# Decoder layer on one core: the bias of the feed-forward part added by TensorE, GELU read from PSUM, and the last pair's sums and the tail's queues in another order

## What was changed

- The scaled sum of the first product is no longer formed on VectorE. TensorE adds to the open accumulation a third product: the inverse of the token's scale (a row of 128 tokens, in an upper, a lower and again an upper part) times b1 (upper, upper, lower part), both in fp32r with three rows. ScalarE's GELU then reads PSUM and multiplies by the token's scale.
- For this the token scales get four more small VectorE operations, the parts are turned by TensorE and copied by ScalarE, and b1 is split once, with one small DMA.
- The last pair's denominators go the way of all others (two adds and a fold on VectorE, then two ones matmuls) in place of eight ones matmuls.
- The transposes and copies of the second weight (`ff_weights(2)`, `(3)`) leave the attention loop for the tail.
- The queues of all four compute engines are reordered in the tail; `y3_bn` is folded into `y3_step`.

```diff
@@ ScalarE
+            def inverse_scales(b, bank):
+                act.wait_ge(inv_pe, b + 1)
+                act.wait_ge(bias_step, 2)
+                act.activation(turned_scales[:, b], ps[0:3, bank], ACT.Copy).then_inc(inv_done, 1)
...
-                if g in (13, 14) and step >= 2:
-                    ff_weights(2 * (g - 13) + step - 2)
+                if g == 13 and step >= 2:
+                    ff_weights(step - 2)
...
-            exps(LAST - 2)
+            exps(LAST - 2, (0,))
             whole_tokens(0)
-            exps(LAST - 1, (0,))
+            exps(LAST - 2, (1,))
+            exps(LAST - 1)
             inverse(GROUPS - 2)
-            exps(LAST - 1, (1,))
+            inverse_scales(0, 7)
+            exps(LAST)
             result_upper(GROUPS - 2)
-            exps(LAST)
             inverse(GROUPS - 1)
-            result_upper(GROUPS - 1)
 
             tables(GELU_SET)
 
             def hidden(i):
                 j = i % SETS
-                act.wait_ge(h_pre, i + 1)
-                act.activation(hid[:, j], hid[:, j], ACT.Gelu).then_inc(h_done, 1)
+                a = TILE_BANKS[j]
+                act.wait_ge(h_pe, i + 1)
+                act.activation(hid[:, j].rearrange("p (a f) -> p a f", f=S), ps[:, a:a + 2], ACT.Gelu, scale=f_deq[:, i:i + 1]).then_inc(h_done, 1)
...
             hidden(0)
             hidden_squares(0)
+            result_upper(GROUPS - 1)
+            attended(1, 0, 7)
+            attended(1, 1, 4)
             hidden(1)
             hidden_squares(1)
-            attended(1, 0, 7)
-            attended(1, 1, 4)
+            hidden(2)
+            ff_weights(2)
+            hidden_squares(2)
             rounded(0)
-            rounded(1)
-            hidden(2)
-            transposed(0)
-            hidden_squares(2)
             token_norms(range(4, 7))
             squares(range(4, 6))
             token_norms(range(7, 8))
             squares(range(6, 8))
+            rounded(1)
+            transposed(0)
+            ff_weights(3)
             transposed(1)
+            token_rounded(range(4, 8))
+            inverse_scales(1, 4)
             rounded(2)
             hidden(3)
-            token_rounded(range(4, 8))
+            whole_tokens(1)
             hidden_squares(3)
-            whole_tokens(1)
             transposed(2)
-            rounded(3)
             hidden(4)
             hidden_squares(4)
+            rounded(3)
+            rounded(4)
+            hidden(5)
             transposed(3)
-            hidden(5)
-            rounded(4)
             hidden_squares(5)
             transposed(4)
+            rounded(5)
             hidden(6)
             hidden_squares(6)
-            rounded(5)
@@ VectorE
+                dve.reciprocal(f_inv[:, cols], f_deq[:, cols]).then_inc(f_scale, 1)
+                dve.wait_ge(f_scale, scaled + 7)
+                dve.tensor_copy(f_parts[:, cols, 0].bitcast(F32R), f_inv[:, cols]).then_inc(f_scale, 1)
+                dve.tensor_copy(f_parts[:, cols, 2].bitcast(F32R), f_inv[:, cols]).then_inc(f_scale, 1)
+                dve.wait_ge(f_scale, scaled + 8)
+                dve.tensor_tensor(f_parts[:, cols, 1].bitcast(F32R), f_inv[:, cols], f_parts[:, cols, 0], ALU.subtract).then_inc(f_scale, 1)
...
+            output_base(0)
             clip(LAST - 2)
+            bias_lower()
             add(LAST - 2)
+            clip(LAST - 1)
             norm(GROUPS - 2)
-            clip(LAST - 1)
+            clip(LAST)
+            add(LAST - 1)
+            add(LAST)
+            fold(GROUPS - 1)
             result_lower(GROUPS - 2)
-            add(LAST - 1)
-            clip(LAST)
-            output_base(0)
-            norm(GROUPS - 1)
-
-            def hidden(i):
-                j = i % SETS
-                a = TILE_BANKS[j]
-                dve.wait_ge(h_pe, i + 1)
-                dve.scalar_tensor_tensor(out=hid[:, j].rearrange("p (a f) -> p a f", f=S), in0=ps[:, a:a + 2], scalar=f_deq[:, i:i + 1],
-                                         in1=b1_sb, op0=ALU.mult, op1=ALU.add).then_inc(h_pre, 1)
+            norm_inverse(GROUPS - 1)
+            norm_result(GROUPS - 1)
...
@@ TensorE
                 for f in range(2):
                     for k in range(DK):
-                        mm = pe.matmul(ps[:, a + f], xq_t[:, i, k], w1_t[:, k, S * f:S * (f + 1)],
-                                       start=k == 0, stop=k == DK - 1)
+                        pe.matmul(ps[:, a + f], xq_t[:, i, k], w1_t[:, k, S * f:S * (f + 1)], start=k == 0, stop=False)
+                for f in range(2):
+                    inv = turned_scales[:, i // BT, (i % BT) * P:(i % BT + 1) * P]
+                    mm = pe.matmul(ps[:, a + f], inv, b1_rows[:, f], start=False, stop=True)
                 mm.then_inc(h_pe, 1)
+
+            def inverse_scales(b, bank):
+                pe.wait_ge(f_scale, 10 * (b + 1))
+                for i in range(BT):
+                    mm = pe.transpose(ps[0:3, bank, i * P:(i + 1) * P], f_parts[:, BT * b + i], ident[:])
+                mm.then_inc(inv_pe, 1)
...
-            scores(LAST - 2)
-            pe.wait_ge(wqt_done, 4)
+            scores(LAST - 2, (0,))
             whole_tokens(0)
-            scores(LAST - 1)
+            scores(LAST - 2, (1,))
+            scores(LAST - 1, (0,))
+            values_sum(LAST - 3)
+            scores(LAST - 1, (1,))
             sums(GROUPS - 2)
-            values_sum(LAST - 3)
-            scores(LAST, (0,))
+            pe.wait_ge(xqt_done, 1)
+            inverse_scales(0, 7)
+            scores(LAST)
             values_sum(LAST - 2)
-            scores(LAST, (1,))
-            pe.wait_ge(norm_done, GROUPS - 1)
-            pe.wait_ge(att_lo, PAIRS + EARLY)
-            attended(1, 1, 4, range(0, EARLY))
-            last_sums()
             values_sum(LAST - 1)
             values_sum(LAST)
+            pe.wait_ge(inv_done, 1)
+            attended(1, 0, 7, range(0, EARLY))
+            sums(GROUPS - 1)
             hidden(0)
             pe.wait_ge(att_lo, GROUPS - 1)
-            attended(1, 1, 4, range(EARLY, PAIRS - 1))
-            hidden(1)
-            pe.wait_ge(xqt_done, 1)
-            attended(1, 0, 7, range(0, PAIRS - 1))
+            attended(1, 0, 7, range(EARLY, PAIRS - 1))
+            pe.wait_ge(norm_done, GROUPS - 1)
+            attended(1, 1, 4, range(0, EARLY))
             pe.wait_ge(att_lo, GROUPS)
             attended(1, 0, 7, range(PAIRS - 1, PAIRS))
+            pe.wait_ge(att_lo, GROUPS - 1)
+            attended(1, 1, 4, range(EARLY, PAIRS - 1))
+            pe.wait_ge(att_lo, GROUPS)
             attended(1, 1, 4, range(PAIRS - 1, PAIRS))
-            hidden(2)
+            hidden(1)
             tokens(2, 7)
             tokens(3, 4)
+            hidden(2)
+            pe.wait_ge(ln2_step, BT + 2)
+            ff_weights(2)
+            ff_weights(3)
             turned(0)
+            turned(1)
             result(0)
-            turned(1)
+            pe.wait_ge(ln2_step, 2 * BT)
+            inverse_scales(1, 4)
+            result(1)
             hidden(3)
-            result(1)
             whole_tokens(1)
...
```

More of the change, by code:

```diff
@@ L166, in decoder_layer @@
         biases = SbufMap(nc, rest, m.at).put("biases", [P, 2 * DK, T], F32)
-        b1_sb, b2_sb = biases[:, 0:2, 0:S], biases[:, 2, 0:D]
+        b1_raw, b2_sb = biases[0:2, 0:2, 0:S], biases[:, 2, 0:D]
+        turned_scales = SbufMap(nc, rest, m.at).put("turned_scales", [P, 2 * DK, T], F32R)[0:3, 0:2, 0:S]
         xq_f = biases[:, 3].rearrange("p (i d) -> p i d", d=D)
@@ L176, in decoder_layer @@
         xq_t = m.put("xq_t", [P, TT, DK, P], BF16)
+        b1_rows = m.put("b1_rows", [P, 2, S], F32R)[0:3]
         m = SbufMap(nc, v_at + 4 * V_TILE, v_at + 8 * V_TILE)
@@ L180, in decoder_layer @@
         sq_x = m.put("sq_x", [P, 2, D], F32)
+        b1_lo = SbufMap(nc, v_at + 4 * V_TILE, v_at + 5 * V_TILE).put("b1_lo", [P, 2, S], F32R)[0:1]
         m = SbufMap(nc, k_at, r_at)
@@ L201, in decoder_layer @@
         wsum, wmean, wscale = small[:, 0:4], small[:, 4:6], small[:, 6:8]
+        f_inv, f_parts = small[:, 8:16], small[:, 16:40].rearrange("p (i s) -> p i s", s=3)
         f_ss, f_ms, f_rms, f_am, f_mx, f_rc, f_deq = (fs[:, TT * n:TT * (n + 1)] for n in range(7))
@@ L240, in decoder_layer @@
         f_sq, f_max, f_var, f_scale = (sem(n) for n in ("f_sq", "f_max", "f_var", "f_scale"))
-        shift_done, xf_done, xq_done, xq_pe, xqt_done, h_pe, h_pre, h_done, h_sq, h_abs, h_mean, h_r, h_scale, h_round, hq_done, hq_pe, hqt_done = (
-            sem(n) for n in ("shift_done", "xf_done", "xq_done", "xq_pe", "xqt_done", "h_pe", "h_pre", "h_done", "h_sq", "h_abs", "h_mean", "h_r",
+        shift_done, xf_done, xq_done, xq_pe, xqt_done, h_pe, h_done, h_sq, h_abs, h_mean, h_r, h_scale, h_round, hq_done, hq_pe, hqt_done = (
+            sem(n) for n in ("shift_done", "xf_done", "xq_done", "xq_pe", "xqt_done", "h_pe", "h_done", "h_sq", "h_abs", "h_mean", "h_r",
```

(130 more changed lines are left out.)

3 lines of the change are left out of this document (removed).

## The computation

```python
q = x @ Wq;  k, v = split(context @ Wkv)
p = exp(clip(q @ k.T * SCALE + mask, -5, 5))        # as the kernel computes it
att = (p @ v) / sum(p)                              # per head
x = layernorm(x + att @ Wo + bo)

def bitlinear(x, w, b):
    xr = x * rsqrt(mean(x * x) + EPS)
    scale = 127.0 / max(abs(xr))                    # one for each token
    xq = clip(round(xr * scale), -128, 127) / scale
    ws = 1.0 / mean(abs(w))
    wq = clip(round(w * ws), -1, 1) / ws
    return xq @ wq.T + b

out = layernorm(x + bitlinear(gelu(bitlinear(x, w1, b1)), w2, b2))
```

## Baseline

| | before |
|---|---|
| median of three executions | 569.0 us |
| the profiled execution's time / its span | 568.5 / 566.8 us |
| TensorE (PE) busy | 517.2 us, 91% |
| VectorE (DVE) busy | 454.8 us, 80% |
| ScalarE (ACT) busy | 356.5 us, 63% |
| GpSimd (POOL) busy | 58.0 us, 10% |
| mean granted TensorE clock | 0.965 |

### Its profile

One profiled execution on the slowest core, in us unless ns is written; L12 is line 12 of the kernel. 1 busy time (PEld: TensorE's weight loads), 2 busy tenths in 40 slices (PEclk: granted clock), 3 DMA queues, 4 the chain that ended last, 5 costly groups with the idle time before them and its releaser, 6 DMA issues.

```text
span 566.8 us, 7642 instructions
## 1 busy us (share of the span) xinstructions
PE 517.2 (91%) x2951; PEld 290.7 (51%) x2951; DVE 454.8 (80%) x599; ACT 356.5 (63%) x444; POOL 58.0 (10%) x63
## 2 busy tenths in 40 slices
PE   5797898999978999999999999999999999996444
PEld 3344676777855444454454454564554454454223
DVE  4597377967566789988998898946999999968986
ACT  1667675675017565666666667527877978738864
POOL 4000032534420000000000000000001000002211
PEclk9899799999989999999999999999999999999777
DMA  5405410002300000000000000105000000000001
GB/s 153 148 15 102 84 38 20 20 1 76 95 19 21 17 20 19 1 19 20 11 9 20 20 1 20 65 1 167 1 19 20 1 0 1 2 0 0 20 19 37
DMA packets 25508, 18.71 MB, mean 33 GB/s; under 512 B 3968, under 2 KB 24368, under 8 KB 25472
## 3 DMA queue, kind: packets, MB, share of 16 engines
q1 hardware_dynamic: 25472, 18.23, 11.6%
HBM read 16.58 MB, written 1.25 MB: 31 GB/s over the span
## 4 chain that ended last, share of the span: by engine, by line
PE 77%; DVE 11%; ACT 6%; issue 3%; DMA 1%; POOL 1%; POOLq 0%; ACTq 0%; DVEq 0%
PE ps L1544 20%; PE ps L1532 16%; PE ps L1493 13%; PE ps L1359 8%; PE ps L1577 4%; PE ps L1553 2%; PE ps L1443 2%; PE ps L1315 2%; PE ps L1403 1%; PE ps L1373 1%; DVE fs L1166 1%; DVE xc L788 1%; PE ps L1412 1%; DMA x_in<-in_x_dram 1%; PE ps L1420 1%
## 5 line engine op out<-in xcount | busy, mean ns | idle before, releaser
L580 ACT ACTIVATE e_buf<-ps,m_bias 128x1024 f32<-128x1024 f32 x128 | 135.7, 1112 | 67.3 <-PE ps L1532 67.2
L1544 PE MATMUL ps<-e_buf,v_all 128*64 128x512 f32 x512 | 123.7, 604 | 0.0
L978 DVE TENSOR_SCALAR e_buf<-e_buf 128x2048 f32<-128x2048 f32 x64 | 78.2, 1222 | 29.7 <-ACT e_buf L580 29.7
L989 DVE TENSOR_TENSOR e_sum<-e_sum,e_buf 128x2048 f32<-128x2048 f32 x31 | 70.8, 2284 | 0.0
L1544 PEld LDWEIGHTS ps<-e_buf,v_all 128*64 128x64 f32 x512 | 31.3, 136 | 60.3 <-issue 60.3
L1532 PE MATMUL ps<-q_hi,k_hi 64*128 64x512 f32 x256 | 57.9, 448 | 0.8 <-ACT e_buf L580 0.7
L1532 PE MATMUL ps<-q_hi,k_lo 64*128 64x512 f32 x256 | 50.7, 392 | 0.0
L1532 PE MATMUL ps<-q_lo,k_hi 64*128 64x512 f32 x256 | 50.3, 389 | 0.0
L1532 PEld LDWEIGHTS ps<-q_hi,k_hi 64*128 64x128 f32 x256 | 24.1, 184 | 49.7 <-issue 43.8
L1315 PE MATMUL ps<-x_t,w_t 128*128 128x512 f32 x72 | 34.8, 627 | 4.5 <-ACT w_t L462 4.4
L516 ACT ACTIVATE v_all<-ps 128x512 f32<-128x512 f32 x32 | 19.1, 598 | 29.4 <-PE ps L1359 29.4
(11 more groups left out here) (219 smaller groups left out, 945.2 us busy)
## 6 DMA issues: line engine op xcount, KB each, us to landing
ctx_raw<-in_ctx_dram SPq DMA_DIRECT2D x8, 256.0 KB, 3.2
w_raw<-in_L_xattn_Wq_dram SPq DMA_DIRECT2D x16, 128.0 KB, 2.3
w_raw<-in_L_xattn_Wkv_dram SPq DMA_DIRECT2D x16, 128.0 KB, 2.3
wf_raw<-in_L_ffn_w_dram SPq DMA_DIRECT2D x2, 1024.0 KB, 6.6
x_in<-in_x_dram SPq DMA_DIRECT2D x1, 1024.0 KB, 5.7
w_rows<-in_L_attn_W_in_dram SPq DMA_DIRECT2D x2, 512.0 KB, 4.5
wv_raw<-in_L_xattn_Wkv_dram SPq DMA_DIRECT2D x1, 1024.0 KB, 12.5
cd_late<-ac_dram SPq DMA_DIRECT2D x4, 256.0 KB, 8.3
```

The source lines that it names most:

```text
L580: act.activation(e_buf[:, u % SLOTS, t], ps[:, 2 * t:2 * t + 2], ACT.Exp, bias=m_bias[:, col:col + 1], scale=AD ** -0.5).then_inc(e_done, 1)
L978: dve.tensor_scalar(e, e, E_LO, E_HI, ALU.max, ALU.min).then_inc(clip_done, 1)
L989: dve.tensor_tensor(e_sum[:], e_sum[:], e_buf[:, u % SLOTS], ALU.add).then_inc(sum_done, 1)
L1544: mm = pe.matmul(ps[AD * h:AD * (h + 1), 4 + g % 2], v_all[:, JT * b + jt, p * P + AD * h:p * P + AD * (h + 1)], e_buf[:, u % SLOTS, t, h] ...
```

## Forecast, written ahead of the run

TensorE was taken to bound the kernel up to the projection's end, VectorE and ScalarE behind it. 569.0 us less 2.5, with up to 1 us more from shorter waits, gave 566.0 us, range 560 to 570 us.

## Measured

Run time stayed within half a per cent, up by 0.47%.

The change makes the kernel slower by half a per cent: a median of 572.04 us against 568.66 us for the kernel before (21 executions of each), ratio 1.0047 with a 95% interval of 1.0025 to 1.0069. The prediction had 566.0 us. The change's times lie in separate heaps, and its median sits in the slowest one; the means, 570.80 and 568.11 us, are 1.0047 apart, the medians 1.0059.

A forecast was written before the change was run, and what follows sets the result against it.

The forecast's parts named there:

- What leaves TensorE's queue ahead of the projection's end leaves the time: Up to the projection's end TensorE is busy without a gap; ScalarE's copies should start some 2.5 us earlier.
- The wait of 1 us for the last normalisation: Ahead of the projection's end, TensorE waits about 1 us for the last normalisation, since the denominators come later.
- VectorE stops being the limit, ScalarE keeps its passes and is the limit: Behind the projection, VectorE loses eight passes, 10.2 us in all; ScalarE keeps its passes and gains 4.7 us.
- The rival that VectorE sets the pace of the last tiles: Last four tiles: if VectorE rather than ScalarE had set their pace, about 561 us; no separate chance given.
- So this stretch stays as long as it was, and so does the drain: From 513.7 to 557.8 us and in the drain behind: length unchanged, most of VectorE's 10.2 us off the path.
- nearly all of the 4.6 us back: Behind the projection, ScalarE wins back nearly all its 4.6 us of waiting for VectorE's scaled sum.
- the bias products were priced for tile 0 alone: Ahead of the projection's end, tile 0's two bias products add at most 0.9 us on TensorE.
- The rival named for slower: Tail: last upper half and token chain queue behind ScalarE work, idling TensorE and VectorE some 5 us: 571 us; no separate chance.

The follow-up runs named there:

- the bias part alone: Kernel before plus bias products, turned scales, GELU from PSUM and the split of b1; sums, second weight's transposes and queue order kept: 569.91 us, ratio 1.0047.

## Afterwards

### Why the prediction was wrong, and what the runs showed

**The measured outcome and its cause.** The change takes 10.2 us of passes off VectorE (3.6 us net over the whole kernel, 454.8 to 451.2 us busy, since the last pair's sums, the split of the bias and small operations come in) and comes out 0.47% slower (1.0025 to 1.0069), where 0.5% faster was forecast. The cause is TensorE in the tail: the change adds sixteen bias products to it, 6.1 us of busy time, and sets two results and the next tile's products in a row, so that TensorE's share of the chain of waits from 513 us on rose from 6.9% to 23.6% (products and results); and a good part of this runs at the lower of the two clock levels, where a result takes 1.89 us instead of 1.05. Filling TensorE's idle time with products that nobody reads, with one wait moved ahead of them, took the change from 572.0 to 566.5 us. The same in the kernel before took it from 568.0 to 567.1 us. Taking the bias products out of the change, without filling, took it to 567.5 us.

**"What leaves TensorE's queue ahead of the projection's end leaves the time": the size failed.** The forecast was 2.5 us; ScalarE's second copy of the projection ended at 514.3 us instead of 515.05 us, 0.7 us earlier. Even this is not clear of the spread: with fillers behind that point only, the kernel before reached it at 514.0 us. The work left the queue as said, but TensorE then waited 0.18 and 1.25 us for VectorE's clipping of the last scores (`clip(LAST - 1)` and `clip(LAST)`), and 0.29 us for the last lower half:

```profile
493.90 1.94 PE L1575 MATMUL ps<-e_buf,v_all 128*64 128x512 f32 x8 [0.18 <-DVE e_buf L1000]
497.09 1.94 PE L1575 MATMUL ps<-e_buf,v_all 128*64 128x512 f32 x8 [1.25 <-DVE e_buf L1000]
```

TensorE came to those values earlier than before, since six pairs' projection (4.3 us) had gone from ahead of them to behind them; and VectorE was later, with the base of the output (1.22 us) and the split of the bias put ahead of its clips. The split is one partition wide and takes as long as a full one:

```profile
489.30 1.21 DVE L1116 TENSOR_TENSOR b_lo<-biases,b_rows 1x1024 fp32r<-1x1024 f32 x1
```

The wait of 1 us for the last normalisation that was forecast did not appear as such. No run moved the split to another place.

**"VectorE stops being the limit, ScalarE keeps its passes and is the limit": right up to 540 us, wrong behind it.** In the change ScalarE is busy for 19.5 of the 20 us from 520 to 540 us:

```profile
520.00:530.00 10.00, 4.01 (x32) 2.90 (x30) 7.66 (x29) 9.96 (x21) 2.20 (x3) 0.53 0.00 0
530.00:540.00 10.00, 7.37 (x49) 4.19 (x48) 8.90 (x25) 9.54 (x15) 2.13 (x3) 0.96 0.09 28
```

From 540 to 560 us it is busy for 6.7 and 8.2 of ten. It waits 2.22 us for a scale of VectorE's, which itself stands behind an output that waited 0.86 us for a half-clock result, and then 1.19 us for tile 6's bias products. With TensorE's waits filled in both kernels the times are 566.5 and 567.1 us, alike within their noise.

The rival that VectorE sets the pace of the last tiles (561 us) did not come out in any total, and the change kept busy shows nothing of it. But with the bias part alone, in the old order and at full clock, the stretch behind the projection took 46.9 us against 48.8 us in the kernel before kept busy: VectorE's passes were worth 1.9 us there in the one execution that was profiled, and the later end of the projection took it back.

**"So this stretch stays as long as it was, and so does the drain": this is the step that failed.** From the end of the projection's copies to the last of VectorE it took 53.2 us (514.3 to 567.5) against 49.5 us (515.05 to 564.6). The three rows below are the change's copy, its last VectorE instruction and that of the kernel before, whose copies stand at 513.68 us with 1.37 us:

```profile
513.63 0.69 ACT L605 ACTIVATE o_t<-ps,bo_sb 128x512 f32<-128x512 f32 x1 [0.70 <-PE ps L1596]
567.12 0.41 DVE L1243 TENSOR_SCALAR y_out<-y_out,fs 128x256 f32<-128x256 f32 x1 [0.44 <-POOL fs L440]
564.18 0.41 DVE L1207 TENSOR_SCALAR y_out<-y_out,fs 128x256 f32<-128x256 f32 x1 [0.43 <-POOL fs L433]
```

With TensorE's waits filled the same stretch took 49.4 us in the change and 48.8 us in the kernel before, and without the bias products 49.5 us. The forecast gave ScalarE nearly all of the 4.6 us back that it had waited ahead of GELU. It got 2.0 us: it still waited 2.7 us, now for the bias products, and 1.1 us with the waits filled. In the drain the last two results took 3.59 us, at half clock, instead of 2.04 us. Two terms were missing from the sum. First, the bias products were priced for tile 0 alone, at 0.9 us; each tile has two, and in the tail they stand between the tile's products and its GELU: 0.66 us a pair at 2.4 GHz, and 1.0 to 1.2 us at 1.2 GHz, over the upper bound of 0.9 us that the forecast set. Second, the profile of before already showed a granted clock of 0.87, 0.79, 0.72 and 0.59 in the tail's ten-microsecond stretches, with TensorE 28% to 64% busy, and a result at 1.05 us in one place and 1.89 in another:

```profile
520.00:530.00 10.00, 2.79 (x23) 1.45 (x20) 9.32 (x33) 8.63 (x21) 4.02 (x5) 0.87 0.01 2
550.00:560.00 10.00, 5.25 (x40) 3.63 (x39) 7.97 (x21) 8.14 (x9) 1.69 (x3) 0.59 0.04 13
539.81 1.05 PE L1674 MATMUL ps<-w_t,hq_t 128*128 128x256 bf16 x8 [1.11 <-ACT hq_t L718]
545.20 1.89 PE L1674 MATMUL ps<-w_t,hq_t 128*128 128x256 bf16 x8
```

The forecast took TensorE's tail for free. It was nearly so while VectorE's passes stood between: filling the waits was worth 1.0 us there, within the noise. With them gone, the same products at half clock are on the path.

The Trainium skill, "TensorE: Matmul & The Clock Gate", section "What's actually happening", says that the observation behind the clock gate runs on freely and is not reset by a kernel's start, so that the point of change differs from run to run. The executions agree in that one and the same kernel had mean clocks of 0.963, 0.969 and 0.978, and took 572, 570 and 566.5 us with them; in which part of the span they differed was seen in none but the profiled one. It need not be the tail alone: profiled executions of these kernels had 0.93 to 1.00 in their first 100 us. That the change's swing is wider (566 to 573 us, against 565.7 to 570.4) fits with more of TensorE on its path.

**The rival named for slower**, ScalarE's order delaying the last pair's upper half and the token chain, to 571 us, gave nearly the right number by the wrong mechanism. TensorE waited 0.29 us for the lower half that follows it, and the token chain reached tile 4's GELU 1.3 us late, of 3 us in all; with the clock full, the same order loses nothing in the total against the kernel before.

**What stays open**: how the loss divides between the products themselves and the order. By the medians, with the products gone the change won 4.5 us, with the second weight's copies back in the loop 2.9 us, with TensorE kept busy 5.5 us; these add up to more than the loss of 3.4 us. That each also moves the points at which the clock changes would explain it, but is not shown. At full clock the new order looks to give back 2 us ahead of the projection's end and to lose 2.5 us behind it, against the bias part in the old order (514.1 and 516.2 us; 49.4 and 46.9 us), from one profiled execution of each. Why the bias part alone, kept busy, took 569.6 us at a mean clock of 0.979 is not known.

### What to carry to other kernels

Work moved from a saturated engine to an idle one is priced at the idle engine's clock, and by where it stands in that engine's chain: if TensorE is granted half its clock in the stretch, count its rows from there at their half-clock length, for every tile, not for the first. When the operations that hid another engine's work go away, put the hidden work into the sum. And where a kernel's times come in heaps, look at the granted clock of each execution before reading one profile, and run the kernel with TensorE's waits filled. In the change that run told a loss by clock from a loss by order. It can fail to: in the kernel with the bias part alone the mean clock rose and the time stayed, 569.9 and 569.6 us. And lay the stretches side by side, since a gain behind one point (1.9 us there) can be hidden by a loss ahead of it.

### What the runs showed of the hardware

- Products that nobody reads, in TensorE's waits, raised the mean clock of the profiled execution from 0.965 to 0.984 in the kernel before, and from 0.963 to 0.981 in the change, though the fillers themselves do nothing. In the bias part alone they raised it from 0.964 to 0.979 in most executions, and the median time moved by 0.3 us only.
- The same kernel, executed again, was granted another clock: 0.963 in fourteen executions of the change and 0.978 in four, 572 us against 566.5 us.
- Three-row products of 128x512 in fp32r took 0.33 us each at full clock (the next instruction started 0.66 us after a pair), the projection's fp32r products of 128 rows 0.23 us from one to the next: few rows bought nothing.
- A VectorE operation on one partition and 1024 columns took 1.21 us, as one on 128 partitions did (1.22).
